# First attention layer: scores as plain fp32 products, two heads at a time, with one bank for transposes and one for context

**Profiler page.** The page is one execution under the profiler, slowest core; times in us unless marked ns, Lnnn a source line. Parts: engine busy times, 40 slices in busy tenths (PEclk is TensorE's granted clock), DMA queues, the critical chain, the costliest instruction groups (busy, mean ns, idle before and its releaser), DMA issues.

```text
span 978.2 us, 18884 instructions
## 1 busy us (share of the span) xinstructions
PE 911.0 (93%) x5768; PEld 802.9 (82%) x5768; DVE 669.5 (68%) x1292; ACT 590.5 (60%) x1492; POOL 401.9 (41%) x638
## 2 busy tenths in 40 slices
PE   3799999997979999999999997999999999999698
PEld 2588788886868998898898896789889889889687
DVE  5546777778656776766776777676677677677754
ACT  3446667675246765865765764676476576577432
POOL 4633333465164434434434645343443353362510
PEclk9959999997989999999999998999999999999899
DMA  7100000010020000000101300000010010010001
GB/s 280 55 1 1 0 0 0 0 45 33 11 87 12 34 25 29 33 15 27 43 11 33 130 12 33 12 34 22 22 43 11 32 43 11 33 44 2 1 3 41
DMA packets 16102, 31.87 MB, mean 33 GB/s; under 512 B 1585, under 2 KB 3890, under 8 KB 15538
## 3 DMA queue, kind: packets, MB, share of 16 engines
q1 hardware_dynamic: 15474, 27.03, 8.0%
q10 hardware_dynamic: 576, 4.19, 1.1%
HBM read 30.17 MB, written 1.05 MB: 32 GB/s over the span
## 4 chain that ended last, share of the span: by engine, by line
PE 78%; DVE 12%; ACT 5%; issue 4%; POOL 1%; DMA 0%; SPq 0%; ACTq 0%; DVEq 0%; POOLq 0%
PE ps_proj L987 13%; PE ps_proj L988 13%; PE ps_proj L989 13%; PE ps_score L987 7%; PE ps_trans L1015 6%; PE ps_score L988 5%; PE ps_score L989 5%; PE ps_score L1015 3%; PE ps_ctx L987 3%; ACT probs L476 2%; PE ps_ctx L988 2%; PE ps_ctx L989 2%; DVE pt_lo L944 2%; PE ps_ctx L1107 2%; DVE xn L698 2%
## 5 line engine op out<-in xcount | busy, mean ns | idle before, releaser
L351 POOL TENSOR_SCALAR probs<-probs,rden 128x256 f32<-128x256 f32 x384 | 180.4, 483 | 341.0 <-DVE rden L719 340.6
L476 ACT ACTIVATE probs<-ps_score,nmax 128x257 f32<-128x257 f32 (+1 forms) x384 | 177.9, 472 | 28.2 <-DVE nmax L713 28.2
L713 DVE TENSOR_REDUCE nmax<-ps_score 128x2 f32<-128x514 f32 (+1 forms) x192 | 131.2, 684 | 26.1 <-PE ps_score L989 24.9
L322 POOL TENSOR_TENSOR w_lo<-w_raw,w_hi 128x512 fp32r<-128x512 f32 x88 | 114.3, 1303 | 63.3 <-ACT w_hi L455 63.3
L944 DVE TENSOR_TENSOR pt_lo<-ps_trans,pt_hi 128x512 fp32r<-128x512 f32 x128 | 87.3, 682 | 5.3 <-ACT pt_hi L643 5.3
L643 ACT ACTIVATE pt_hi<-ps_trans 128x512 fp32r<-128x512 f32 x128 | 77.0, 602 | 20.7 <-PE ps_trans L1015 20.7
L1015 PE MATMUL ps_trans<-ident,probs 128*128 128x128 f32 x512 | 78.1, 275 | 11.5 <-DVE pt_lo L944 11.3
L987 PE MATMUL ps_proj<-ht_hi,w_lo 128*128 128x512 f32 x192 | 79.5, 414 | 7.0 <-issue 6.9
L987 PE MATMUL ps_score<-kt_hi,qt_lo 128*128 128x258 f32 x256 | 81.4, 318 | 0.0
L894 DVE SCALAR_TENSOR_TENSOR kt_lo<-ps_proj,cols,kt_hi 128x512 fp32r<-128x512 f32 x64 | 47.9, 751 | 44.3 <-ACT kt_hi L606 43.7
L621 ACT ACTIVATE cx_hi<-ps_ctx,cols 128x256 fp32r<-128x256 f32 x128 | 60.9, 476 | 28.3 <-PE ps_ctx L989 24.1
(11 more groups left out here) (131 smaller groups left out, 2727.5 us busy)
## 6 DMA issues: line engine op xcount, KB each, us to landing
w_raw<-in_weights SPq DMA_DIRECT2D x88, 256.0 KB, 2.7
vrow<-in_vrows ACTq DMA_DIRECT2D x2, 1024.0 KB, 7.1
x_sb<-in_x SPq DMA_DIRECT2D x1, 1024.0 KB, 5.3
ct_raw<-in_ctxt SPq DMA_DIRECT2D x1, 1024.0 KB, 7.0
vtmp<-in_vrows ACTq DMA_DIRECT2D x1, 1024.0 KB, 11.2
xn<-in_vrows ACTq DMA_DIRECT2D x1, 1024.0 KB, 8.5
out<-x_sb SPq DMA_DIRECT2D x2, 512.0 KB, 2.9
rows<-in_rows SPq DMA_DIRECT2D x1, 640.0 KB, 9.9
```

Source lines behind the costliest of these rows:

```text
L322: nc.gpsimd.tensor_tensor(w_lo[:, c:c + UNIT], w_raw[:, u % RING, :], w_hi[:, c:c + UNIT].bitcast(f32), ALU.subtract).then_inc(w_lo_ready, 1)
L351: last = nc.gpsimd.tensor_scalar(e, e, rden[:, n % LIVE, c:c + 1], 1.0, ALU.mult, ALU.mult)
L476: last = nc.scalar.activation(probs[:, n % LIVE, c, 0:width], score_banks(n, width)[:, c, :], ACT.Exp, bias=nmax[:, n % LIVE, c:c + 1], ac ...
L713: nc.vector.tensor_reduce(nmax[:, n % LIVE, :], score_banks(n, width), AX.X, ALU.max, negate=True)\
```

**Starting point.**

- median time: 979.55 us
- span of the profiled execution: 978.2 us
- TensorE busy: 911.0 us (93%)
- VectorE busy: 669.5 us (68%)
- ScalarE busy: 590.5 us (60%)
- GpSimd busy: 401.9 us (41%)
- first attention layer, groups: about 48 to 222 us of the span
- granted TensorE clock, 50 to 60 us: 0.50
- granted TensorE clock, 60 to 100 us: 0.79
- granted TensorE clock, 100 to 220 us: 1.00

**Task.**

```python
x = layer_norm(hidden_states, ln1_w, ln1_b)                       # (4, 256, 256)
q = (x @ q_w + q_b).reshape(B, LQ, H, HD).transpose(0, 2, 1, 3)   # H = 16, HD = 16
k = (encoder_hidden_states @ k_w + k_b).reshape(B, LK, H, HD).transpose(0, 2, 1, 3)
v = (encoder_hidden_states @ v_w + v_b).reshape(B, LK, H, HD).transpose(0, 2, 1, 3)
scores = jnp.einsum('bhqd,bhkd->bhqk', q, k) * scale
scores = jnp.where(mask, scores, mask_value)
attn = jax.nn.softmax(scores, axis=-1)
out = jnp.einsum('bhqk,bhkd->bhqd', attn, v)
hidden = out.transpose(0, 2, 1, 3).reshape(B, LQ, D) @ cproj_w + cproj_b + residual
```

**Change tried.** The queries and keys of the first layer are kept as plain fp32 (`q0`, `k0`), written by one VectorE instruction per tile in place of a high half by ScalarE and a low half by VectorE. The scores are one fp32 product per 128 queries instead of three fp32r ones; two heads, in neighbouring groups of 32 rows, are done in one call at every even step, chunk by chunk and head by head. The four banks of the score tile now hold the scores of four items. The transposes all go to `ps_trans`, the context all to `ps_ctx`; transposes of item n wait for the low half of item n - 1, where they waited for that of item n - 2, and the first context of a batch waits for the low half of the context of the batch before.

```diff
@@ names and banks @@
-        q0_hi, q0_lo = at("q0_hi", 32 * KB, [P, NTOK], f32r), at("q0_lo", 36 * KB, [P, NTOK], f32r)
-        k0_hi, k0_lo = at("k0_hi", 40 * KB, [P, NTOK], f32r), at("k0_lo", 44 * KB, [P, NTOK], f32r)
+        q0, k0 = at("q0", 32 * KB, [P, NTOK]), at("k0", 40 * KB, [P, NTOK])
...
-                return ps_score[:, n % 2, 0, :].rearrange("p (c k) -> p c k", c=QC)
+                return ps_score[:, n // 2 % 2, n % 2, :].rearrange("p (c k) -> p c k", c=QC)
...
-        def trans0(n):
-            return ps_score[:, n % 2, 1, :]
-
-        def ctx0(b):
-            return (ps_ctx, ps_trans)[b % 2]
@@ scalar @@
-            def kq0_tile(i, t, tile):
...
-                nc.scalar.activation(dst[:, half * HALF:(half + 1) * HALF], ps_proj[:, t % 2, :], ACT.Identity,
-                                     bias=col_at(w + "0", i + k)).then_inc(A.kq_hi, 1)
...
-                        nc.scalar.activation(p0_hi[:, n % 4, :], trans0(n), ACT.Copy).then_inc(A.pt_hi, 1)
-                    for t in before[n]:
-                        kq0_tile(i, t, tiles[t])
+                        nc.scalar.activation(p0_hi[:, n % 4, :], ps_trans[:, :], ACT.Copy).then_inc(A.pt_hi, 1)
@@ vector @@
-                hi, lo = (k0_hi, k0_lo) if w == "k" else (q0_hi, q0_lo)
-                dve.wait_ge(A.kq_hi, i * LEAD0 + (KQ0_TILES.index(tile) + 1) + SEED)
-                tok = slice(half * HALF, (half + 1) * HALF)
-                nc.vector.scalar_tensor_tensor(out=lo[:, tok], in0=ps_proj[:, t % 2, :],
-                                               scalar=col_at(w + "0", i + k), in1=hi[:, tok].bitcast(f32),
-                                               op0=ALU.add, op1=ALU.subtract).then_inc(A.kq_lo, 1)
+                dst = k0 if w == "k" else q0
+                if k:
+                    dve.wait_ge(A.score, i * ITEMS + (half + 1) * ITEMS // 2 + SEED)
+                dve.wait_ge(A.proj, i * NTILE0 + (NT + t + 1) + SEED)
+                nc.vector.tensor_scalar(dst[:, half * HALF:(half + 1) * HALF], ps_proj[:, t % 2, :],
+                                        col_at(w + "0", i + k), None, ALU.add).then_inc(A.kq_lo, 1)
@@ tensor @@
-                rows_j = slice(j * SLOT, (j + 1) * SLOT)
                 need = m // ITEMS * 4 + (2 if b < 2 else 4)
                 pe.wait_ge(A.kq_lo, i * 4 + need + SEED)
-                pe.wait_ge(A.exp, i * ITEMS + (m - 1) + SEED)
+                pe.wait_ge(A.exp, i * ITEMS + (m - 2) + SEED)
                 for c in range(QC):
                     q = b * S + c * P
-                    last = mm3(score_banks(m, S)[:, c, :], both((q0_hi, q0_lo), rows_j, slice(q, q + P)),
-                               both((k0_hi, k0_lo), rows_j, slice(b * S, (b + 1) * S)), True, True)
-                last.then_inc(A.score, 1)
+                    for k in range(2):
+                        rows_j = slice((j + k) * SLOT, (j + k + 1) * SLOT)
+                        last = pe.matmul(score_banks(m + k, S)[:, c, :], q0[rows_j, q:q + P],
+                                         k0[rows_j, b * S:(b + 1) * S], start=True, stop=True)
+                        if c == QC - 1:
+                            last.then_inc(A.score, 1)
...
-                        pe.wait_ge(A.cx_lo, i * B + (b - 1) + SEED)
+                        pe.wait_ge(A.cx_lo, i * B + b + SEED)
...
-                        transposes(A, n, first, trans0(n), n - 1)
-                    if n < ITEMS and n + 3 < (ITEMS if last_group else 2 * ITEMS):
-                        scores0(i, n + 3)
+                        transposes(A, n, first, ps_trans, n)
+                    if n < ITEMS and n % 2 == 0 and n + 4 < (ITEMS if last_group else 2 * ITEMS):
+                        scores0(i, n + 4)
```

More of the change, by code:

```diff
@@ L540, in group @@
                         alone(act)
-                        nc.scalar.activation(c0_hi[:, (b - 1) * S:b * S], ctx0(b - 1)[:, 0:S], ACT.Identity,
+                        nc.scalar.activation(c0_hi[:, (b - 1) * S:b * S], ps_ctx[:, 0:S], ACT.Identity,
                                              bias=col_at("v0", i)).then_inc(A.cx_hi, 1)
@@ L544, in group @@
                         layer_norm(1, 0)
-                    for t in behind[n]:
-                        if tiles[t][0] != "o":
-                            kq0_tile(i, t, tiles[t])
                     if n == W0_AT and not last:
@@ L557, in group @@
                         split_hi(ROUND_FFN0, SPLIT0_AT[n])
-            kq0_tile(0, 0, KQ0_TILES[0])
-            kq0_tile(0, 1, KQ0_TILES[1])
-            kq0_tile(0, 2, KQ0_TILES[2])
             exps(A, 0, 0, S)
-            kq0_tile(0, 3, KQ0_TILES[3])
             exps(A, 1, 0, S)
@@ L790, in group @@
                         dve.wait_ge(A.pt_hi, first + n + 1 + SEED)
-                        nc.vector.tensor_tensor(p0_lo[:, n % 4, :], trans0(n), p0_hi[:, n % 4, :].bitcast(f32),
+                        nc.vector.tensor_tensor(p0_lo[:, n % 4, :], ps_trans[:, :], p0_hi[:, n % 4, :].bitcast(f32),
                                                 ALU.subtract).then_inc(A.pt_lo, 1)
@@ L799, in group @@
                         dve.wait_ge(A.cx_hi, i * B + b + SEED)
-                        nc.vector.scalar_tensor_tensor(out=c0_lo[:, tok], in0=ctx0(b - 1)[:, 0:S],
+                        nc.vector.scalar_tensor_tensor(out=c0_lo[:, tok], in0=ps_ctx[:, 0:S],
                                                        scalar=col_at("v0", i), in1=c0_hi[:, tok].bitcast(f32),
@@ L1103, in context @@
                     if j == 0:
-                        pe.wait_ge(A.cx_lo, i * B + (b - 1) + SEED)
+                        pe.wait_ge(A.cx_lo, i * B + b + SEED)
                     for kc in range(QC):
                         for part in (p0_lo, p0_hi):
-                            last = pe.matmul(ctx0(b)[:, 0:S], v0_now[:, QC * b + kc, j, :],
+                            last = pe.matmul(ps_ctx[:, 0:S], v0_now[:, QC * b + kc, j, :],
                                              part[:, m % 4, kc * S:(kc + 1) * S],
@@ L1131, in _ @@
             scores0(0, 0)
-            scores0(0, 1)
             kq0_tile(0, 3, KQ0_TILES[3])
```

**Effect.** Run time went up by 1.2%.

The changed kernel takes 991.35 us (median of six runs, 986.05 to 998.26) against 979.97 us; the ratio is 1.012, 95% interval 1.0081 to 1.0158. It is slower by 11 us, where 976 us had been forecast.

What follows compares the result with a forecast made beforehand. TensorE was to bound even steps at 2.2 us, the one-bank transpose ring odd steps at 2.05. Pairs +7, context +8, output tiles -12, query and key tiles -3, start -4 sum to -4: 976 us, 8 in 10 between 962 and 1006.

Steps and rivals of the forecast that it cites:

- The transposes have one bank now, a ring of 2.05 us: First attention layer, odd steps: transposes wait for the previous item's low half, 2.05 us instead of 1.1; 32 pairs lose 7 us.
- Four products cost 1.1 us a pair: Scores on TensorE: four plain fp32 products in a row take 1.1 us per pair of heads, where twelve took 1.8.
- two readings: Score products' price: at least 0.27 us each in a row, or double price with two row groups side by side; both 1.1.
- The rival, a pair's scores at 1.9 to 2.2 us: Row groups not side by side, products near twice the floor: even steps 3.1 us, about 1002 us; slower overall given 0.40.
- Output tiles fall into odd steps' gaps, -12: Output projection tiles, about 0.75 us each, fall into TensorE's gaps in odd steps 16 times: -12 us.
- One context bank adds 8 us: The context bank, no longer doubled, adds about 0.5 us at each of 16 batch ends: 8 us.
- Query and key tiles lose one of two passes behind them, -3: Query and key projection tiles of the first layer lose one of two passes behind them: about -3 us.
- The slow-clock start gives -4: The layer's start at a granted clock of 0.50, where TensorE's share is larger: an estimated -4 us.
- The pace, the context and the tiles were forecast to come to 0: First layer: pairs +7 us, context bank +8, output tiles -12, query and key tiles about -3.

**Why the prediction was wrong.**

- **The main cause.** The change took TensorE's score work from 1.80 to 1.06 us per pair of heads and lost more than that by leaving the transposes a single bank. The transposes of one item, the ScalarE copy of the high half (`p_hi`) and the VectorE low half (`p_lo`) form a ring of 2.18 us (157.00, 157.71, 158.34, 159.18 us in the trace). So the step with no scores, 1.1 us of TensorE work, takes 2.18 us as well, and a pair of steps 4.38 us where it had taken 4.04. Two versions of the changed kernel show the ring's worth, both with the projection tiles confined to one bank: with the freed bank as a second transpose bank the kernel took 960.68 us, with that bank unused 994.59. With the second bank the transposes no longer waited for the low half, and at full clock a group of 16 items took 40.0 us against 46.4: 26 us in the layer are the ring's. The rest of the 34 us came with a clock that stayed at full.
- **"The transposes have one bank now, a ring of 2.05 us": right in kind, short in size.** The ring was named, and that odd steps would stand at it. The handovers were put at 0.15 us; they are 0.27 (0.09 to ScalarE, 0.03 to VectorE, 0.15 back to TensorE). 0.13 us in 32 pairs is 4 us.
- **"Four products cost 1.1 us a pair": right for the call.** Measured 1.06. The prediction took 0.27 us as the least that a product can cost; from start to start it is 0.22, and the call's ends make up the rest. Of its two readings the one without side by side work is right: with both products of one head next to each other instead of alternating heads, the call took 1.07 us and the kernel 992.28. The rival, a pair's scores at 1.9 to 2.2 us, is dead. The Trainium skill (FP8 and Floating Point Precision, TensorE Precision Notes) counts four passes for true fp32; the trace has two matmul records for each product, 0.11 us apart, so it does not show four passes of the 0.12 us that an fp32r product of 256 columns took.
- **"Output tiles fall into odd steps' gaps, -12": the step that failed most.** Three of a group's four output tiles do stand in odd steps (the fourth comes behind the last item, where no gap is), but these are the steps where a batch ends, and there the ring is not 2.05 or 2.18 us long. ScalarE copies the finished context and takes two exponentials before `p_hi`, so the step takes 3.23 to 3.32 us in the three places of a group. Forecast were 2.05 plus 0.5 for the context bank; before the change the step took 2.70 to 2.80, output tile included. The tile costs nothing of its own there, but the longer ring costs more than the tile did. Beyond three plain steps of the same kernel, these three take 3.2 us a group where they took 2.2; the forecast, with the context bank and all four tiles, was 1 us less and not 1 more. That is 2 us a group, 8 us in all.
- **"One context bank adds 8 us": the wait is there, the bank is not what costs.** TensorE waits 8.3 us for the context's low half. With the freed bank as a second context bank the kernel took 996.8 us against 994.59 with it unused: the transposes then waited 29.8 us where they had waited 25.7, and the step at a batch end took 3.24 us either way. What lengthens it is the order of ScalarE's work.
- **"Query and key tiles lose one of two passes behind them, -3": nothing gained.** The two steps of a group with such a tile exceed a plain even step by 1.91 and 1.39 us after the change and by 1.89 and 1.38 before. TensorE's own products fill that time, so a pass less on the engines behind them gives it nothing.
- **"The slow-clock start gives -4": about right, and the clock took it back.** At the context copy of the second batch the changed kernel is 2.1 us ahead (81.37 against 83.44 us). The same stretch of a later group at full clock, from the first transposes to that copy, cost it 2.4 us more (150.30 to 174.87 against 145.34 to 167.47). The start is thus worth about 4.5 us, an estimate from these two. The forecast had no falls of the clock after it. The clock was 0.57 between 112 and 120 us, and fell again near 124 to 132, 184 to 188 and 228 to 232, in a stage where the kernel before had 1.00 from 80 to 220 us. The group with the first two of these falls took 48.5 us (81.37 to 129.85), the next one 45.0. The times of the six runs go with it: the fastest, 986.05 us, has a mean clock of 0.974, the two slowest, 995.42 and 998.26, have 0.959 and 0.961. With unread filler products in the odd steps the clock stayed at 1.00 and the kernel took 990.36 us against 994.59 without them, though the filler lengthened each group by 1.4 us. About 10 us is thus an estimate of the clock's worth.
- **The sum.** The pace, the context and the tiles were forecast to come to 0 and the start to -4. In place of the 0, a group at full clock took 3.0 us more, 12 us in four. Against the forecast, about 1.0 of it is the ring's size, 2.0 the steps at batch ends and 0.8 the query and key tiles, less about 1.0 between the last item of a group and the third of the next, a gain that the forecast did not have. In the profiled execution the changed kernel is 2.1 us ahead at the second batch's copy, then loses 6.4, 3.0 and 4.5 us in the three groups between such copies and 3.6 us from there to the layer's end, 15.5 in all; it is one of the slower of the six runs, whose median is 11.4 us above the kernel before. How much of the last two losses is the clock's is not separated. That 4 x 3.0 lies close to 11.4 is in part luck, since the gain at the start and the falls of the clock both stand beside it.

**What to carry to other kernels.**

When a change pays for cheaper work on the busy engine with a buffer, write down the ring that the buffer closes, with every instruction that stands in it in the order of each engine, and compare the ring with the busy engine's shortest step, not with its mean. Do it for each kind of step: work that an engine does only now and then, as the copy of a finished context here, lengthened the ring from 2.18 to 3.23 us in just the steps whose gaps were counted on. Work that is removed from one step of two gives nothing if a ring holds the other. A ring may pass through work of another item: the row maxima of a later item, placed ahead of the low half on VectorE, made a 2.98 us ring out of the same single bank.

**What the runs showed of the hardware.**

- A plain fp32 product of 32 rows and 256 columns costs about 0.22 us at full clock (two recorded matmuls, 0.11 us apart), against about 0.12 us for one fp32r product and 0.9 us for the six of a head. Two heads in neighbouring groups of 32 rows were no cheaper than the same products in another order (1.06 and 1.07 us a call).
- The granted clock fell to its lower level several times in mid-layer in the kernel where TensorE stood idle for 1.09 us in every second step. The same waits also ran at 1.00 from 132 to 180 us, so they do not bring it down each time. It stayed at 1.00 when about 0.7 us of each such wait was filled, and in the run with two transpose banks. With the changed banks and the old products, where the transposes waited for the low half in 42 of 64 steps, it stood at 0.50 to 0.76 in each 40 us of 240. The Trainium skill (TensorE: Matmul & The Clock Gate, Why this matters for your kernels) warns that idle gaps between bursts of products bring the clock down; the traces agree in direction, with gaps for the transposes no longer than 1.1 us in the changed kernel.
